# First indices turned by small loads, the pair copy shared, splits and third-layer products placed anew

**Trace summary.** How to read it: one execution, slowest core, us unless ns; L and a number is a source line. 1 busy time by engine, 2 the same in 40 slices (tenths; PEclk the granted TensorE clock), 3 DMA queues, 4 the chain that set the end, 5 groups by cost and what they waited for, 6 DMA issues and landing times.

```text
span 181.7 us, 4331 instructions
## 1 busy us (share of the span) xinstructions
PE 164.8 (91%) x1807; PEld 129.7 (71%) x1807; DVE 86.7 (48%) x179; ACT 53.0 (29%) x79; POOL 102.5 (56%) x111
## 2 busy tenths in 40 slices
PE   6899977988896989889999997999999799999983
PEld 5645434866764867768898885888888688888982
DVE  2623168986898971352462313456141434602322
ACT  0043095529314812212132212123212212201114
POOL 3777777777777777777777777777772000000000
PEclk9955899999998899999999999999999999999998
DMA  1999999655999722222252232225221000000000
GB/s 40 235 257 226 247 364 385 222 176 122 338 372 292 269 62 58 51 60 56 51 171 55 46 58 55 46 55 160 60 58 29 0 0 0 0 0 0 0 4 0
DMA packets 9879, 21.25 MB, mean 117 GB/s; under 512 B 2943, under 2 KB 4486, under 8 KB 9868
## 3 DMA queue, kind: packets, MB, share of 16 engines
q1 hardware_dynamic: 6146, 13.31, 22.4%
q0 software_dynamic: 3488, 7.30, 17.6%
q10 hardware_dynamic: 234, 0.48, 1.0%
HBM read 19.51 MB, written 1.57 MB: 116 GB/s over the span
## 4 chain that ended last, share of the span: by engine, by line
PE 74%; DVE 14%; POOL 3%; issue 3%; DMA 3%; ACT 1%; DVEq 0%; POOLq 0%
PE sum_ps L706 24%; PE gram_ps L706 14%; DVE w_lo L480 6%; PE gram_ps L691 6%; PE turn_ps L734 5%; PE sum_ps L885 4%; PE feat_ps L679 4%; POOL gathered L279 3%; DMA gathered<-in_L_rec_emb_tables,rows 3%; PE sum_ps L716 2%; PE sum_ps L717 2%; PE sum_ps L721 2%; PE gram_ps L875 2%; DVE sums L513 2%; PE sum_ps L875 2%
## 5 line engine op out<-in xcount | busy, mean ns | idle before, releaser
L279 POOL DMA_INDIRECT gathered<-in_L_rec_emb_tables,rows x104 | 100.6, 967 | 31.9 <-issue 30.5
L706 PE MATMUL sum_ps<-w_hi,h_hi 128*128 128x512 f32 (+1 forms) x72 | 30.2, 420 | 0.0
L403 ACT ACTIVATE h_hi<-turn_ps 128x512 fp32r<-128x512 f32 (+1 forms) x21 | 12.2, 579 | 54.7 <-PE turn_ps L734 54.7
L706 PE MATMUL sum_ps<-w_lo,h_hi 128*128 128x512 f32 (+1 forms) x72 | 27.9, 388 | 0.0
L706 PE MATMUL sum_ps<-w_hi,h_lo 128*128 128x512 f32 (+1 forms) x72 | 27.9, 388 | 0.0
L480 DVE TENSOR_TENSOR w_lo<-w_raw,w_hi 128x256 fp32r<-128x256 f32 (+1 forms) x68 | 23.7, 420 | 5.6 <-ACT w_hi L368 5.6
L487 DVE COPY feat<-feat_ps 128x256 f32<-128x256 f32 (+2 forms) x16 | 8.5, 528 | 26.0 <-PE feat_ps L679 26.0
L519 DVE SCALAR_TENSOR_TENSOR h_lo<-turn_ps,h_hi 128x512 fp32r<-128x512 f32 (+1 forms) x21 | 14.0, 665 | 13.4 <-ACT h_hi L403 13.4
L368 ACT ACTIVATE w_hi<-w_raw 128x1024 fp32r<-128x1024 f32 (+1 forms) x17 | 16.8, 1049 | 6.7 <-DMA w_raw<-in_L_rec_tw 6.7
L679 PE MATMUL feat_ps<-ident,gathered 128*128 128x128 f32 x104 | 15.9, 274 | 1.9 <-ACT feat L380 1.0
L706 PE MATMUL gram_ps<-w_hi,h_hi 128*128 128x512 f32 (+1 forms) x48 | 16.9, 352 | 0.1
(11 more groups left out here) (90 smaller groups left out, 194.9 us busy)
## 6 DMA issues: line engine op xcount, KB each, us to landing
w_raw<-in_L_rec_tw SPq DMA_DIRECT2D x4, 1024.0 KB, 8.3
w_raw<-in_L_rec_tw SPq DMA_DIRECT2D x6, 512.0 KB, 5.9
gathered<-in_L_rec_emb_tables,rows POOLq DMA_INDIRECT x104, 2.9
xpart<-xpart_dram SPq DMA_DIRECT2D x3, 512.0 KB, 3.3
b<-in_L_rec_tb SPq DMA_DIRECT2D x2, 512.0 KB, 11.3
xpart_dram<-share_stage SPq DMA_DIRECT2D x2, 512.0 KB, 9.7
bw1s<-in_L_rec_bw SPq DMA_DIRECT2D x1, 512.0 KB
xpart_dram<-sums SPq DMA_DIRECT2D x1, 512.0 KB
```

The costliest lines, as they stand in the source:

```text
L279: pool.indirect_dma_start(out=gat[:, k, :], out_offset=None, in_=all_rows, in_offset=bass.IndirectOffsetOnAxis(ap=rows[:, col:col + 1], ax ...
L403: act.activation(dst, turn_ps[half][:, 0:width].rearrange("p (k b) -> p k b", b=P), ACT.Relu).then_inc(turn_hi[half], 1)
L706: m = pe.matmul(dst, h[part == 2][:, k, :], w[part == 1][:, k, cols], start=step == 0, stop=step == 3 * count - 1)
```

**Timings so far.**

| what | before |
|---|---|
| time, median of 3 runs (lowest, highest) | 183.39 us (182.97, 184.12) |
| time of the profiled execution | 183.46 us |
| its span, first to last instruction | 181.7 us |
| TensorE matmul busy | 164.8 us, 91% |
| VectorE busy | 86.7 us, 48% |
| ScalarE busy | 53.0 us, 29% |
| GpSimd busy | 102.5 us, 56% |
| mean granted TensorE clock | 0.959 of full speed |
| chain that ended last, by engine | PE 74%, DVE 14%, POOL 3%, issue 3%, DMA 3%, ACT 1% |

**Reference program.**

```python
x = dense                                            # 2048 x 13
for w, b in bot_params:                              # 13 -> 512 -> 256 -> 128
    x = jax.nn.relu(x @ w + b)
feats = jax.vmap(lambda tbl, idx: tbl[idx])(emb_tables, indices)      # 26 tables of 12500 x 128
T = jnp.concatenate([x[None], feats], axis=0).transpose(1, 0, 2)
Z = jnp.einsum('bie,bje->bij', T, T)
R = Z[:, TRIU_I, TRIU_J]                             # 351 pairs
x = jnp.concatenate([x, R], axis=1)                  # 479 wide
for i, (w, b) in enumerate(top_params):              # 479 -> 1024 -> 1024 -> 512 -> 256 -> 1
    y = x @ w + b
    x = jax.nn.sigmoid(y) if i == n_top - 1 else jax.nn.relu(y)
```

**Patch.** Three things are changed.

- Indices. The row list `prow` is loaded first, then two small DMAs, one on SyncE's queue and one on ScalarE's, bring the indices of the first chunk's first four tables already turned, one sample to a partition, in place of the rows that TensorE turned. Four small VectorE operations and eight memsets make the row numbers from them. GpSimd starts its first four gathers on these, and waits for the old path's rows with the fifth. The old path's loads come behind, and its chain of operations stands behind the small one on VectorE.
- Pairs. The skewed copy is split by columns of the gram: ScalarE copies the first 14 as soon as the first of the two transposes is done, VectorE the other 13 behind the second.
- Order. The first chunk's `cut`s are placed anew among VectorE's other work, so that fewer stand ahead of the first layer's sums. The first chunk's first layer gets an order of its own on TensorE (`first_alone`). In the loop six third-layer products stand ahead of the second half of the gram, and the turn of the pairs comes after product 22 and not 20.

```diff
@@ -113,7 +113,7 @@
         zs, zs_at = new("gram", [P, NF, ZB])
         both, _ = new("gram_by_sample", [P, WRAP, ZB])
         xpart, xpart_at = new("xpart", [P, n1])
-        sums, _ = new("sums", [P, n1])
+        sums, sums_at = new("sums", [P, n1])
         sums3, sums3_at = new("sums3", [P, n3])
         b1, _ = new("b1", [P, n2])
         b2, _ = new("b2", [P, n3])
...
@@ -130,6 +130,11 @@
         prob, _ = new("prob", [P, CHUNKS])
         assert place[0] <= nc.sbuf_usable_end, place[0] - nc.sbuf_usable_end
 
+        idx_t = at("idx_t", [P, GROUPS[0]], I32, sums_at)
+        idx_w = at("idx_w", [P, GROUPS[0]], F32, sums_at + 32)
+        idx_r = at("idx_r", [P, GROUPS[0]], F32, sums_at + 64)
+        base_t = at("base_t", [P, GROUPS[0]], F32, sums_at + 96)
+
         w0h = at("w0_hi", [P, n1], F32R, h1_at)
         w0l = at("w0_lo", [P, n1], F32R, h1l_at)
         w0raw = at("w0_raw", [P, n1], F32, h1l_at)
...
@@ -193,6 +198,8 @@
         ident_step, ident_ready = sem("ident_step"), sem("ident_ready")
         chain = sem("vector_chain")
         late_rows = sem("late_rows_ready")
+        idx_t_in, base_set, first_rows = sem("idx_t_in"), sem("base_set"), sem("first_rows_ready")
+        first_chain = sem("first_chain")
         early_turned, bcol_ready = sem("early_turned"), sem("bcol_ready")
         bot_full = sem("bot_full")
         bot_act, bot_dve = sem("bot_read_scalar"), sem("bot_read_vector")
...
@@ -228,6 +235,11 @@
         def row_of(i, j):
             return P + i * NF - i * (i + 1) // 2 + j - i - 1
 
+        def skewed(first, end):
+
+            corner = both[:, 1 + first:2 + first, first:first + 1]
+            return bass.AP(corner.tensor, corner.offset, [list(corner.ap[0]), [ZB + 1, end - first], [ZB, ND]])
+
         def load_w1(queue, t):
 
             for i in range(NJ * t, NJ * (t + 1)):
...
@@ -240,6 +252,12 @@
                 queue.dma_start(w1raw[at_p:at_p + (ND - 1) * (n - 1) + 1:ND - 1, t, :],
                                 tw0[row_of(a, a + ND + 1):row_of(a, a + ND + 1) + n, :]).then_inc(w1_in[t], DMA)
 
+        def load_first(queue, odd):
+
+            queue.dma_start(idx_t[odd * SUB:(odd + 1) * SUB, :],
+                            indices[odd:2 * GROUPS[0]:2, 0:B:2 * CHUNKS].rearrange("k s -> s k"),
+                            allow_slow_non_contiguous=True).then_inc(idx_t_in, DMA)
+
         w1_loads = [NJ, 2 * NJ - 1 - ND + NJ, 1]
         piece = [(w0h[:, :], w0l[:, :], w0raw[:, :], w0_in)]
         first = [(w1h[:, t, :], w1l[:, t, :], w1raw[:, t, :], w1_in[t]) for t in range(3)]
...
@@ -264,13 +282,15 @@
                 out=w1raw[:, 2, :], out_offset=None, in_=tw0,
                 in_offset=bass.IndirectOffsetOnAxis(ap=prow[:, 0:1], axis=0),
             ).then_inc(w1_in[2], DMA)
-            pool.wait_ge(turn_lo[0], 1)
+            pool.wait_ge(first_rows, 1)
             all_rows = tables.rearrange("t v e -> (t v) e")
 
             for c in range(CHUNKS):
                 if c == 1:
                     pool.wait_ge(late_rows, 1)
                 for g, size in enumerate(GROUPS):
+                    if c == 0 and g == 1:
+                        pool.wait_ge(turn_lo[0], 1)
                     if c > 0:
 
                         pool.wait_ge(turned, NG * (c - 1) + g + 1)
...
@@ -284,9 +304,10 @@
 
         @block.sync
         def _(sp):
+            sp.dma_start(prow[:, :], pair_row).then_inc(prow_in, DMA)
+            load_first(sp, 1)
             sp.dma_start(idx_i[:, :], indices).then_inc(idx_in, DMA)
             sp.dma_start(ends[:, :], table_ends).then_inc(idx_in, DMA)
-            sp.dma_start(prow[:, :], pair_row).then_inc(prow_in, DMA)
             sp.dma_start(den[:, :], dense.rearrange("(p c) k -> p (c k)", c=CHUNKS)).then_inc(den_in, DMA)
             sp.dma_start(bw0s[:, :], bw0).then_inc(bw0_in, DMA)
             sp.dma_start(brow[0:4, :], bb0.rearrange("(m p) -> m p", p=P)).then_inc(bias_in, DMA)
...
@@ -390,10 +411,8 @@
                                ACT.Copy).then_inc(gram_act, 1)
 
             def pairs(c):
-                act.wait_ge(blocks_turned, 2 * c + 2)
-                blocks = both[:, 1:2, 0:1]
-                skewed = bass.AP(blocks.tensor, blocks.offset, [list(blocks.ap[0]), [ZB + 1, NF], [ZB, ND]])
-                act.activation(prs[:, :, :], skewed, ACT.Copy).then_inc(pairs_read, 1)
+                act.wait_ge(blocks_turned, 2 * c + 1)
+                act.activation(prs[:, 0:JA, :], skewed(0, JA), ACT.Copy).then_inc(pairs_read, 1)
                 act.wait_ge(pairs_turned, c + 1)
                 act.activation(rh[:, :, :], gram_ps[1][0:PK, 0:3 * P].rearrange("p (t b) -> p t b", t=3),
                                ACT.Copy).then_inc(pair_hi, 1)
...
@@ -407,6 +426,7 @@
                 act.wait_ge(bot_full, n + 1)
                 act.activation(dst, early_ps[n % 4][:, :], ACT.Relu, bias=bcol[:, n:n + 1]).then_inc(bot_act, 1)
 
+            load_first(act, 0)
             act.wait_ge(idx_in, 2 * DMA)
             load_w1(act, 1)
             act.wait_ge(early_turned, 4)
...
@@ -471,11 +491,11 @@
 
         @block.vector
         def _(dve):
-            def cut(i):
+            def cut(i, first=0, end=PARTS):
                 dve.wait_ge(w_hi, i + 1)
                 hi, lo, raw = piece[i][0:3]
                 n = hi.shape[-1] // PARTS
-                for part in range(PARTS):
+                for part in range(first, end):
                     cols = slice(part * n, (part + 1) * n)
                     dve.tensor_tensor(lo[:, cols], raw[:, cols], hi[:, cols].bitcast(F32), ALU.subtract).then_inc(w_lo, 1)
 
...
@@ -501,6 +521,8 @@
                 for first_column, count in ((0, NF), (NF, ND)):
                     dve.transpose(both[:, first_column:first_column + count, :],
                                   zs[:, 0:count, :]).then_inc(blocks_turned, 1)
+                dve.wait_ge(blocks_turned, 2 * c + 2)
+                dve.tensor_copy(prs[:, JA:NF, :], skewed(JA, NF)).then_inc(pairs_read, 1)
 
             def pairs(c):
                 dve.wait_ge(pair_hi, c + 1)
...
@@ -551,6 +573,19 @@
 
 
 
+            for k in range(GROUPS[0]):
+                for odd in range(2):
+                    dve.memset(base_t[odd * SUB:(odd + 1) * SUB, k:k + 1], float((2 * k + odd) * vocab)).then_inc(base_set, 1)
+            dve.wait_ge(idx_t_in, 2 * DMA)
+            dve.tensor_scalar(idx_w[:, :], idx_t[:, :], 0.0, float(vocab), ALU.is_lt, ALU.mult).then_inc(first_chain, 1)
+            dve.wait_ge(first_chain, 1)
+            dve.scalar_tensor_tensor(out=idx_r[:, :], in0=idx_w[:, :], scalar=0.0, in1=idx_t[:, :],
+                                     op0=ALU.add, op1=ALU.add).then_inc(first_chain, 1)
+            dve.wait_ge(first_chain, 2)
+            dve.tensor_scalar(idx_r[:, :], idx_r[:, :], 0.0, float(vocab - 1), ALU.max, ALU.min).then_inc(first_chain, 1)
+            dve.wait_ge(first_chain, 3)
+            dve.wait_ge(base_set, 2 * GROUPS[0])
+            dve.tensor_tensor(rows[:, 0:GROUPS[0]], idx_r[:, :], base_t[:, :], ALU.add).then_inc(first_rows, 1)
             dve.wait_ge(idx_in, 2 * DMA)
             given, wrapped, row = (x[:, :].rearrange("f (p c) -> f c p", c=CHUNKS) for x in (idx_i, idx_n, idx_f))
             first_chunk, later_chunks = slice(0, 1), slice(1, CHUNKS)
...
@@ -561,7 +596,7 @@
                 link(dve.tensor_scalar(row[:, cs, :], row[:, cs, :], ends[:, 0:1], ends[:, 1:2], ALU.max, ALU.min))
                 if cs == first_chunk:
                     dve.wait_ge(early_turned, 1)
-                    dve.tensor_copy(rows[:, 0:n_tab], turn_ps[0][:, 0:n_tab]).then_inc(turn_lo[0], 1)
+                    dve.tensor_copy(rows[:, GROUPS[0]:n_tab], turn_ps[0][:, GROUPS[0]:n_tab]).then_inc(turn_lo[0], 1)
             dve.wait_ge(early_turned, 2)
             dve.tensor_copy(denT[:, :], turn_ps[1][0:n_dense, :]).then_inc(turn_lo[1], 1)
             dve.wait_ge(early_turned, 3)
...
@@ -600,24 +635,27 @@
             share(2, stage2)
             share(3, stage3)
             cut(W2)
+            cut(W2 + 1, 0, 2)
             features(0, 5)
-            cut(W2 + 1)
+            cut(W2 + 1, 2, 4)
+            cut(W2 + 2, 0, 3)
             features(0, 7)
-            cut(W2 + 2)
+            cut(W2 + 2, 3, 4)
+            cut(W2 + 3)
             gram_out(0)
             turn_blocks(0)
-            cut(W2 + 3)
+            cut(W2 + 4)
+            cut(W2 + 5, 0, 2)
             pairs(0)
-            cut(W2 + 4)
-            cut(W2 + 5)
-            cut(W2 + 6)
+            cut(W2 + 5, 2, 4)
 
             dve.wait_ge(xp_stored[0], DMA)
             add_bias(0, 1, xpart[:, 0:BANK])
-            cut(W2 + 7)
+            cut(W2 + 6)
             add_bias(1, 1, xpart[:, BANK:2 * BANK])
             relu_lo(h1l[:, 0:4, :], h1h[:, 0:4, :], 0, 1)
             relu_lo(h1l[:, 4:8, :], h1h[:, 4:8, :], 1, 1)
+            cut(W2 + 7)
             cut(W3)
             cut(W3 + 1)
             cut(W3 + 2)
...
```

(57 more changed lines are left out.)

**Effect.** Change in run time: -0.71%.

The changed kernel takes 182.05 us, the median of 17 runs (181.47 to 184.71), against 183.39 us for the kernel before, the median of 17 (182.88 to 184.85). The ratio is 0.9929, 95% interval 0.9904 to 0.9954: 0.7% faster, 1.3 us.

What follows compares the result with a forecast made beforehand. TensorE's order of work from about 42 us was taken to set the end, with GpSimd's unpausing gathers behind it. The terms 0.8 - 2.6 - 3.2 + 0.3 gave -4.7 us, shaded to 179.2 us, range 177.4 to 181.8.

Steps and rivals of the forecast that it cites:

- The start: Index chain behind the small one, some 1.5 us later, delaying bottom layers; meeting the last gather at 42 us: 0.5-1 us lost.
- The gathers: At the start, with the row list loaded first and a short vector chain, first gather 0.3 to 0.8 us sooner.
- The splits: VectorE's weight splits: 1.7 us of TensorE's waits for sums and a feature turn's 0.9 us wait go, about 2.6 us.
- The loop: Third-layer products fill 0.46 and 0.6 us, 3.2 us in three passes; the pair turn gives back about 0.1 a pass.
- The cap: Last gather, landing at 139.4 and read at 142.6 us, limits TensorE's total gain to near 5 us.
- The way to a slower time: Small 4-byte transposing loads land 3 us late, holding gathers and bottom layers; clock stays low longer: 184.5 us.

Runs made afterwards that it cites:

- second profile: The changed kernel run again unchanged, against its own first profiled execution of 183.37 us, for a second trace: 182.44 us.

**Why the prediction was wrong.**

The forecast was 179.2 us; the kernel takes 182.05, above the range's end of 181.8. The direction was right, the gain was 1.3 us instead of 4.2. The main cause of the small gain: two losses at the start ate most of what the loop gives. In the trace nearer the median the loop gains 3.3 us (115.6 to 112.3 us from the feature turn behind the last splits, in the loop's first pass, to the end), and the kernel comes to that turn 2.1 us late. The lateness has two parts: an index part that costs 2.7 us there where 0.8 was forecast, and a new split order that gives back 0.6 of it where 2.6 was forecast, since VectorE's queue took the rest. These are the two steps that failed.

**The start: the forecast had 0.5 to 1 us lost; it was 2.7, the first step that failed.** It had the long index chain start about 1.5 us later, and it starts 1.8 us later, at 4.62 us for 2.84. That the bottom layers and the last gather of the first chunk meet at 42 us was read rightly; in the chain that ended last, in the kernel before (start, us, what):

```profile
37.25 4.71 DMA gathered<-in_L_rec_emb_tables,rows
```

The gather landed at 41.96 us and TensorE turned at 42.01. Two paths that meet leave each other no slack, and the forecast gave no reason why half of the delay should be absorbed. Nothing absorbed it. TensorE's queue has the turns of all index rows ahead of the bottom layers' first product, so that product moved 1.9 us, the second bottom layer 2.3, the third 2.7, and the last feature turn of the first chunk 2.7. With everything but the index part the kernel ran at 0.9803 of before, with it at 0.9929: 2.3 us. The index part alone on the kernel before cost 1.2 us (0.2% to 1.0%); why it costs less there isn't settled, and the two intervals leave much room. That the delay of the chain is what costs, and not the small 4-byte loads, is shown by the kernel before with its index load merely issued later: its chain starts 1.5 us late, and it is 1.3 us slower (ratio 1.0070), as with the index part. Its gathers are late too, by 1.3 us, but with the index part alone they are 0.5 us early and the price is the same, so it isn't theirs.

The 1.8 us of the chain became 2.7 because TensorE ran at its slower rate for longer: the first bottom layer, from its first product to the second layer's, took 9.1 us for 8.7, and the second 9.4 for 9.0 (9.14, 17.80 and 26.77 us before, 11.01, 20.08 and 29.47 after).

The Trainium skill, page "TensorE: Matmul & The Clock Gate", section "Step-by-step: what each phase is for", says that only weight loads are pulled ahead on TensorE and that the matmuls stay in program order. The traces agree: no bottom product passed the index turns that stood before it, though the dense inputs were turned at 7.7 us and copied out by 10.0. That copy too stood behind the index chain, in VectorE's queue.

**The gathers: right in size, worth nothing.** The first one left 0.55 us sooner, within the 0.3 to 0.8 forecast. But the chain that sets the end runs through the bottom layers at the start, and the last gather of all had 3.8 us of slack. With the index load issued late the gathers start 1.3 us later than before, and the time was that of the kernel with the index part alone, whose gathers start 0.5 us sooner.

**The splits: 2.6 us forecast, 0.6 kept; the second step that failed.** Its first half held. The sums no longer stand behind twelve splits, and the second turn of the sums is 0.8 us late where the last feature turn was 2.7 late, a gain of 1.9 for the 1.7 forecast, the shared pair copy's 0.4 included. Its second half, that the 0.9 us wait of a feature turn behind the last splits goes too, is what failed: it grew to 2.7 us. Placing the splits anew doesn't remove it. First the kernel before, then the changed one:

```profile
50.10 4.11 DVE L480 TENSOR_TENSOR w_lo<-w_raw,w_hi 128x256 fp32r<-128x256 f32 x12
...
58.73 6.79 DVE L480 TENSOR_TENSOR w_lo<-w_raw,w_hi 128x256 fp32r<-128x256 f32 x20
...
61.12 0.93 PE L679 MATMUL feat_ps<-ident,gathered 128*128 128x128 f32 x7
...
65.44 0.56 DVE L487 COPY feat<-feat_ps 128x384 f32<-128x384 f32 x1
66.14 0.41 PE L679 MATMUL feat_ps<-ident,gathered 128*128 128x128 f32 x2 [0.88 <-DVE feat L487]
```

```profile
59.50 8.13 DVE L500 TENSOR_TENSOR w_lo<-w_raw,w_hi 128x256 fp32r<-128x256 f32 x24
...
60.34 0.93 PE L717 MATMUL feat_ps<-ident,gathered 128*128 128x128 f32 x7
...
63.53 0.66 PE L717 MATMUL feat_ps<-ident,gathered 128*128 128x128 f32 x4 [0.89 <-ACT feat L401]
...
67.54 0.55 DVE L507 COPY feat<-feat_ps 128x384 f32<-128x384 f32 x1
68.24 0.41 PE L717 MATMUL feat_ps<-ident,gathered 128*128 128x128 f32 x2 [2.68 <-DVE feat L507]
```

From 59.5 to 67.6 us VectorE does 24 splits without a pause, 8.1 us, and the feature copy that TensorE needs stands behind them, whatever time TensorE gained before. Before they were 20 and took 6.8 us: four of the splits that stood ahead of the second half of the sums now stand here. That is where the 2.1 us come from: the block starts 0.8 us later and is 1.3 us longer. Added up over the queue it is the same: VectorE's idle time between 38 us and that copy was 3.9 us before and 2.8 after, and the pair copy added 0.4 to its work. With the last 20 splits a quarter as wide the wait was gone and the kernel took 180.02 us instead of 182.05.

One gain that the forecast didn't have was lost the same way. In the kernel before TensorE waits 0.8 and then 1.3 us for the sums, and after these waits its granted clock is 0.50 of full speed, 1.2 GHz, from 58 to 60 us; nine products of the second layer take 3.7 us (57.40 to 61.12). With the waits down to one of 0.8 us the same nine take 2.2 us (58.16 to 60.34). So at 61 us TensorE was 0.8 us ahead of the kernel before, and then waited 0.9 us for ScalarE and 2.7 for VectorE.

**The loop: right in the changed kernel.** Three passes of 0.46 and 0.6 us, less 0.1 a pass, made 2.9; the traces show 2.8 and 3.3, and behind that feature turn none of the loop's waits on VectorE's sums or feature copies is left in the second one. Put alone on the kernel before, the pair copy and the third-layer order gave 1.8 us (ratio 0.9900, 0.9845 to 0.9955), so the forecast isn't borne out there. In the traced execution the last gather held TensorE in the third pass, read 2.85 us after its issue at 138.88.

Some 0.3 us of the 3.3 are of another kind. Half a gram, 128 small products, takes 1.5 to 1.9 us in the first two passes of the loop in every trace, while the gathers are being issued, and the second half in the third pass, when they are done, takes 1.26 or 1.27. The first half in the third pass falls on that border: 1.56 us before, 1.27 in the changed kernel, whose gathers end earlier, and 1.70 with the loop part alone, whose gathers end late.

**The cap: right, and not the limit here.** It was named at about 5 us; the full change never came near it.

**The way to a slower time: the loads.** The small loads did not land 3 us late; they took 2.2 and 2.4 us from issue to landing. The part of it that held is the delay of the bottom layers and a slower rate of TensorE that lasted longer.

The sum, as forecast: 0.8 - 2.6 - 2.9 = -4.7 us. As traced: +2.7 - 0.6 - 3.3 = -1.2 us.

**What to carry to other kernels.**

Before putting new work at the head of an engine's queue, list what stands behind it there and follow that to the next engine: here four tiny operations and two small loads made the first gather 0.55 us earlier, and a longer chain behind them in the same queue, which set the end, 1.8 us later. And where two paths meet, a delay of either is a delay of the whole. A wait that ends on a busy engine need not go when that engine's other work is placed anew: here an earlier wait became shorter and the later one grew, from 0.9 to 2.7 us. Taking work off the queue ahead of the awaited instruction removed it; putting that instruction first was not tried. So add up the busy time of the queue from the place of the change to the next instruction that others wait for, and ask whether it was idle, before the gains ahead of it are counted.

**What the runs showed of the hardware.**

The granted clock and the durations disagree in one stretch. In the kernel before the windows view (the stretch, its length, the busy time of PE, PEld, DVE, ACT and POOL, the granted clock, DMA share, GB/s) gives 0.50 of full speed, 1.2 GHz, ahead of the second bottom layer, and 1.00 from 20 us on. A weight load takes 0.34 us at 19.51 and 0.19 at 20.10, so here the two agree:

```profile
15.00:18.00 3.00, 3.00 (x12) 2.17 (x11) 1.55 (x4) 1.06 (x1) 2.12 (x3) 0.50 0.93 242
...
19.51 0.34 PEld L885 LDWEIGHTS sum_ps<-bot,bw1s 128*128 128x128 f32 x1 [0.52 <-issue]
20.10 0.19 PEld L885 LDWEIGHTS sum_ps<-bot,bw1s 128*128 128x128 f32 x1 [0.25 <-issue]
```

In the second profile of the changed kernel the same view gives 1.00, 2.4 GHz, and the same loads take the same 0.34 us, to 23.2 us:

```profile
15.00:18.00 3.00, 3.00 (x4) 0.66 (x2) 0.62 (x1) 1.50 (x2) 2.22 (x3) 1.00 0.90 238
...
22.64 0.34 PEld L940 LDWEIGHTS sum_ps<-bot,bw1s 128*128 128x128 f32 x1 [0.52 <-issue]
23.22 0.19 PEld L940 LDWEIGHTS sum_ps<-bot,bw1s 128*128 128x128 f32 x1 [0.24 <-issue]
```

So the record of the clock, and a mean granted clock of 0.998 for this execution against 0.959 for before, can't be read as a faster TensorE; durations of one shape can. The Trainium skill, page "TensorE: Matmul & The Clock Gate", section "Seeing it yourself", warns that on this chip the trace's events of the clock gate have been seen to be unreliable; these two traces agree.

That loads turned faster at 20.1 us in one trace and at 23.2 in the other is also part of the late start: from its first matmul to the third bottom layer's the second layer took 8.97 us before (17.80 to 26.77) and 9.39 after (20.08 to 29.47).

Where TensorE had waited, its rate fell in all four traces with the old order of splits (before, index part alone, late index load, loop part alone): behind waits of 0.8 and 1.3 us seven or eight second-layer products start 0.43 us apart, and the next ones 0.23 apart again. In the second profile of the changed kernel, with one wait of 0.8 us there, they start 0.23 us apart throughout. No run changes these waits alone. The two windows:

```profile
58.00:60.00 2.00, 2.00 (x6) 1.61 (x5) 1.87 (x5) 2.00 (x4) 1.39 (x3) 0.50 1.02 359
```

```profile
58.00:60.00 2.00, 2.00 (x11) 1.54 (x9) 1.22 (x4) 1.74 (x3) 1.68 (x2) 1.00 1.09 326
```

The gram's small products are slower beside the gathers. The first half of a gram in the third pass, before, changed, and with the loop part alone:

```profile
136.37 1.56 PE L691 MATMUL gram_ps<-feat 128*27 128x27 f32 x128
```

```profile
136.47 1.27 PE L729 MATMUL gram_ps<-feat 128*27 128x27 f32 x128
```

```profile
134.78 1.70 PE L696 MATMUL gram_ps<-feat 128*27 128x27 f32 x128
```

The last gather was issued at 136.57, 135.84 and 138.88 us. No run shows what slows the products, the gathers' issue or their data.

Single gathers can take far longer to issue than the usual 0.94 us: 3.95 us at 50.89 in the execution with the loop part alone. What held it isn't shown.
